# Second routing by one exact fp32 one-hot product, and expert weights awaited in three groups

## The diff under test

In `route`, the two bf16 parts of a name become one fp32 number, the name of the choice plus one, computed by GpSimd's iota before the loop. A chunk's one-hot matrices are no longer made by two wide comparisons on VectorE with products on ScalarE and GpSimd behind them, but by sixteen operations on VectorE, each a comparison with one column as its operand; eight of them multiply by the name in the same operation. TensorE's product is fp32 with 73 columns in place of bf16 with 146. The operations that put the two parts together fall away. The semaphore of the weights becomes three, for expert 0, experts 1 to 3 and experts 4 to 7. The second weights of experts 4 to 7 are loaded by SyncE in `run_experts` and no more in `route`; the block that waited for all weights is gone, and VectorE waits for its expert's group when it copies an expert's first weights.

```diff
--- before.py
+++ after.py
@@ -1658,6 +1658,10 @@
                                                  in1=flat(xs[x_at]), op0=ALU.mult, op1=ALU.add).then_inc(fin_done, 1)
 
 
+EARLY = 4
+W_GROUPS = (range(0, 1), range(1, 4), range(4, E))
+
+
 def expert_phase(nc, a):
 
     keep, weights = ExitStack(), ExitStack()
@@ -1676,7 +1680,9 @@
             e["row_of"] = sb("row_of", [P, COLS], I32)
             e["name_of"] = sb("name_of", [P, COLS], I32)
             e["dest_of"] = sb("dest_of", [P, COLS], U32)
-            e["w_loaded"] = weights.enter_context(nc.semaphore("ew_loaded"))
+            w_groups = [weights.enter_context(nc.semaphore(f"ew_of{x}")) for x in range(len(W_GROUPS))]
+            e["w_of"] = [w_groups[g] for g, xs in enumerate(W_GROUPS) for x in xs]
+            e["w_through"] = weights.enter_context(nc.semaphore("ew_through"))
             route(nc, e)
             run_experts(nc, e)
         combine(nc, e)
@@ -1714,44 +1720,30 @@
         past = sb("r_past", [P, COLS, E]); ended = sb("r_ended", [P, COLS])
         n8 = [sb(f"r_n8_{k}", [P, E]) for k in range(4)]; n8i = sb("r_n8i", [P, E], I32)
 
-        lane_b = sb("r_lane_b", [P, P], BF16); tile_b = sb("r_tile_b", [P, COLS], BF16); lane_1 = sb("r_lane_1", [P, 1])
-        code_i = sb("r_code_i", [P, TILES], I32); code = [sb(f"r_code{j}", [P, TILES]) for j in range(TOPK)]
-        slot_i = sb("r_slot_i", [P, TILES], I32); tile_at = sb("r_tile_at", [P, TILES], BF16); row_at = sb("r_row_at", [P, TILES], BF16)
+        code_i = [sb(f"r_code_i{j}", [P, TILES], I32) for j in range(TOPK)]; code = [sb(f"r_code{j}", [P, TILES]) for j in range(TOPK)]
+        slot_i = sb("r_slot_i", [P, TILES], I32); tile_at = sb("r_tile_at", [P, TILES]); row_at = sb("r_row_at", [P, TILES])
         CHUNK = 8
         PARTS = TILES // CHUNK
-        row_hot = [sb(f"r_row_hot{k}", [P, CHUNK, P], BF16) for k in two]; tile_hot = [sb(f"r_tile_hot{k}", [P, CHUNK, COLS], BF16) for k in two]
-
-        parts_at = [sb(f"r_parts_at{k}", [P, CHUNK, 2, COLS], BF16) for k in two]
-        named = sb("r_named", [P, 2, COLS]); code_at = sb("r_code_at", [P, COLS], I32); group = sb("r_group", [P, COLS]); dest = sb("r_dest", [P, COLS]); spare_i = sb("r_spare_i", [P, 1], I32); spare_row = sb("r_spare_row", [P, 1])
+        row_hot = [sb(f"r_row_hot{k}", [P, CHUNK, P]) for k in two]; name_at = [sb(f"r_name_at{k}", [P, CHUNK, COLS]) for k in two]
+        named = sb("r_named", [P, COLS]); dest = sb("r_dest", [P, COLS]); spare_i = sb("r_spare_i", [P, 1], I32); spare_row = sb("r_spare_row", [P, 1])
         rank_ps, count_ps, name_ps, bup_ps = ps("r_rank_ps"), ps("r_count_ps"), ps("r_name_ps"), ps("r_bup_ps")
         consts, step, bup_loaded, bup_turned = sem("r_consts"), sem("r_step"), sem("r_bup_loaded"), sem("r_bup_turned")
         shares_ready = sem("r_shares_ready")
-        hot_ready, ranked, rows_hot, tiles_hot, lanes_put, codes_put, slots_named, lg_ready, lg_exp = (
-            sem(f"r_{n}") for n in ("hot_ready", "ranked", "rows_hot", "tiles_hot", "lanes_put", "codes_put", "slots_named", "lg_ready", "lg_exp"))
+        hot_ready, ranked, names_put, slots_named, lg_ready, lg_exp = (
+            sem(f"r_{n}") for n in ("hot_ready", "ranked", "names_put", "slots_named", "lg_ready", "lg_exp"))
 
         with nc.Block() as block:
             @block.gpsimd
             def _(pool):
                 pool.iota(spare_i[:, :], pattern=[[1, 1]], base=B * T, channel_multiplier=1).then_inc(consts, 1)
-                pool.iota(code_i[:, :], pattern=[[TOPK, TILES]], base=0, channel_multiplier=0).then_inc(consts, 1)
-                pool.tensor_copy(lane_b[:, :], lane_f[:, :]).then_inc(consts, 1)
-                pool.tensor_copy(tile_b[:, :], tile_f[:, :]).then_inc(consts, 1)
-                pool.wait_ge(consts, 4)
+                for j in range(TOPK):
+                    pool.iota(code_i[j][:, :].rearrange("p (b t) -> p b t", t=NT), pattern=[[T * TOPK, B], [TOPK, NT]], base=1 + j, channel_multiplier=NT * TOPK).then_inc(consts, 1)
+                pool.wait_ge(consts, 3)
                 pool.tensor_copy(spare_row[:, :], spare_i[:, :]).then_inc(consts, 1)
-                pool.tensor_copy(code[0][:, :], code_i[:, :]).then_inc(consts, 1)
-                pool.wait_ge(consts, 6)
-                pool.tensor_scalar(lane_1[:, :], spare_row[:, :], float(1 - B * T), None, ALU.add).then_inc(consts, 1)
-                pool.tensor_scalar(code[1][:, :], code[0][:, :], 1.0, None, ALU.add).then_inc(consts, 1)
-                pool.wait_ge(consts, 8)
+                for j in range(TOPK):
+                    pool.tensor_copy(code[j][:, :], code_i[j][:, :]).then_inc(consts, 1)
                 pool.wait_ge(shares_ready, 1)
                 pool.dma_start(a["share_d"].rearrange("(b p r) n -> p b (r n)", b=B, p=P), share_of[:, :, :].rearrange("p (b t) k -> p b (t k)", b=B)).then_inc(a["share_stored"], 16)
-                for k in range(TOPK * PARTS):
-                    j, part = divmod(k, PARTS)
-                    codes = code[j][:, part * CHUNK:(part + 1) * CHUNK].unsqueeze(2).broadcast_to([P, CHUNK, COLS])
-                    if k >= 2:
-                        pool.wait_ge(slots_named, k - 1)
-                    pool.wait_ge(tiles_hot, k + 1)
-                    pool.tensor_tensor(parts_at[k % 2][:, :, 1, :], tile_hot[k % 2][:, :, :], codes, ALU.mult).then_inc(codes_put, 1)
 
             @block.scalar
             def _(act):
@@ -1759,22 +1751,16 @@
                 act.activation(pr[:, :, :].rearrange("p a b -> p (a b)"), z8[0][:, :, :].rearrange("p a b -> p (a b)"), ACT.Exp).then_inc(lg_exp, 1)
                 for x in range(E):
                     for c in range(DC):
-                        act.dma_start(a["wup"][:, c, x, :], a["w_up"][x, c * P:(c + 1) * P, :]).then_inc(a["w_loaded"], 16)
+                        act.dma_start(a["wup"][:, c, x, :], a["w_up"][x, c * P:(c + 1) * P, :]).then_inc(a["w_of"][x], 16)
                 act.wait_ge(bup_turned, 1)
                 act.activation(a["bup"][:, :, :].rearrange("p e f -> p (e f)"), bup_ps[:, 0:E * FC], ACT.Copy)
-                act.wait_ge(consts, 8)
-                for k in range(TOPK * PARTS):
-                    if k >= 2:
-                        act.wait_ge(slots_named, k - 1)
-                    act.wait_ge(tiles_hot, k + 1)
-                    act.activation(parts_at[k % 2][:, :, 0, :], tile_hot[k % 2][:, :, :], ACT.Copy, scale=lane_1[:, 0:1]).then_inc(lanes_put, 1)
 
             @block.sync
             def _(sp):
                 sp.dma_start(bup_rows[:, :], a["b_up"].rearrange("e (f p) -> (e f) p", p=P)).then_inc(bup_loaded, 16)
-                sp.dma_start(a["bdn"][:, :, :].rearrange("p e f -> p (e f)"), a["b_down"].rearrange("e f -> (e f)").partition_broadcast(P)).then_inc(a["w_loaded"], 16)
-                for x in range(E):
-                    sp.dma_start(a["wdn"][:, x, :, :], a["w_down"][x].rearrange("(f p) n -> p f n", p=P)).then_inc(a["w_loaded"], 16)
+                sp.dma_start(a["bdn"][:, :, :].rearrange("p e f -> p (e f)"), a["b_down"].rearrange("e f -> (e f)").partition_broadcast(P)).then_inc(a["w_of"][0], 16)
+                for x in range(EARLY):
+                    sp.dma_start(a["wdn"][:, x, :, :], a["w_down"][x].rearrange("(f p) n -> p f n", p=P)).then_inc(a["w_of"][x], 16)
 
             @block.tensor
             def _(pe):
@@ -1786,11 +1772,9 @@
                 pe.matmul(count_ps[:, 0:TILES * E], ones[:, :], hot, start=True, stop=True).then_inc(ranked, 1)
 
                 for k in range(TOPK * PARTS):
-                    pe.wait_ge(rows_hot, k + 1)
-                    pe.wait_ge(lanes_put, k + 1)
-                    pe.wait_ge(codes_put, k + 1)
+                    pe.wait_ge(names_put, k + 1)
                     for t in range(CHUNK):
-                        last = pe.matmul(name_ps[:, 0:2 * COLS], row_hot[k % 2][:, t, :], parts_at[k % 2][:, t, :, :].rearrange("p a c -> p (a c)"),
+                        last = pe.matmul(name_ps[:, 0:COLS], row_hot[k % 2][:, t, :], name_at[k % 2][:, t, :],
                                          start=k == 0 and t == 0, stop=k == TOPK * PARTS - 1 and t == CHUNK - 1)
                     last.then_inc(slots_named, 1)
 
@@ -1864,7 +1848,7 @@
                 then(dve.tensor_tensor(full(dst), full(src), counts, ALU.subtract))
                 then(dve.tensor_tensor(full(dst), rank_ps[:, 0:TILES * E].rearrange("p (t e) -> p t e", e=E), full(dst), ALU.add))
                 then(dve.tensor_tensor(full(dst), full(dst), tall(n8[3][:, :]), ALU.add))
-                dve.wait_ge(consts, 8)
+                dve.wait_ge(consts, 6)
                 for j in range(TOPK):
                     then(dve.tensor_tensor(full(src), full(dst), full(z8[1 + j]), ALU.mult))
                     then(dve.tensor_reduce(z1[j][:, :], full(src), AX.X, ALU.add))
@@ -1876,26 +1860,20 @@
```

(50 more changed lines are left out.)

## The computation

```python
probs = jax.nn.softmax(h @ wg, axis=-1)
topv, topi = jax.lax.top_k(probs, K)              # K = 2
topv = topv / topv.sum(-1, keepdims=True)
w = (topv[..., None] * jax.nn.one_hot(topi, E, dtype=h.dtype)).sum(-2)
h1 = jax.nn.gelu(jnp.einsum('bsd,edf->ebsf', h, w1) + bb1[:, None, None, :])
y = jnp.einsum('ebsf,efd->ebsd', h1, w2) + bb2[:, None, None, :]
moe = jnp.einsum('ebsd,bse->bsd', y, w)
return layernorm(h + moe, g2, b2)
```

## Baseline

| | before |
|---|---|
| time, median of 3 runs | 2382.41 us (2381.87 to 2386.33) |
| profiled execution, time | 2382.76 us |
| profiled execution, span on the core | 2381.0 us |
| TensorE busy | 2115.8 us (89%) |
| VectorE busy | 1580.9 us (66%) |
| ScalarE busy | 1379.6 us (58%) |
| GpSimd busy | 1308.5 us (55%) |
| mean granted clock | 0.965 |

### Profiler output for the unedited kernel

The page is one execution under the profiler, slowest core; times in us unless marked ns, Lnnn a source line. Parts: engine busy times, 40 slices in busy tenths (PEclk is TensorE's granted clock), DMA queues, the critical chain, the costliest instruction groups (busy, mean ns, idle before and its releaser), DMA issues. The chain is left out here.

```text
span 2381.0 us, 53208 instructions
## 1 busy us (share of the span) xinstructions
PE 2115.8 (89%) x17514; PEld 1544.4 (65%) x17515; DVE 1580.9 (66%) x4064; ACT 1379.6 (58%) x2463; POOL 1308.5 (55%) x2193
## 2 busy tenths in 40 slices
PE   2788898898999999999999999999927999999990
PEld 1355556665666655666666666767626999999990
DVE  4688876974345787777777767887774444444445
ACT  3588886654555877777777787777811222222222
POOL 5555615557776552333333257888834555665563
PEclk9999999999999999999999999999958999999995
DMA  6877946654655775566555556556373422222224
GB/s 174 203 197 189 223 106 177 143 131 130 167 156 140 196 182 120 133 144 147 137 145 125 122 124 140 146 145 150 82 256 86 106 37 35 35 38 37 36 35 148
DMA packets 227041, 311.02 MB, mean 131 GB/s; under 512 B 30142, under 2 KB 163224, under 8 KB 220570
## 3 DMA queue, kind: packets, MB, share of 16 engines
q1 hardware_dynamic: 197450, 259.17, 43.9%
q0 software_dynamic: 22864, 36.66, 7.8%
q10 hardware_dynamic: 6528, 12.58, 1.5%
HBM read 206.67 MB, written 102.56 MB: 130 GB/s over the span
## 5 line engine op out<-in xcount | busy, mean ns | idle before, releaser
L1628 DVE TENSOR_REDUCE mx<-s_ps 128x2 f32<-128x512 f32 (+1 forms) x1024 | 661.4, 684 | 205.1 <-PE s_ps L1187 118.3
L1310 ACT ACTIVATE ex<-t_ps 128x512 f32<-128x512 f32 (+1 forms) x1280 | 680.0, 581 | 147.9 <-PE t_ps L1216 119.5
L1216 PE MATMUL t_ps<-qs,ks 123*128 123x256 bf16 x2048 | 350.1, 276 | 6.7 <-ACT ex L1310 4.1
L1239 PE MATMUL pv_ps<-ex,va 128*17 128x256 f32 (+1 forms) x5120 | 329.9, 375 | 2.1 <-ACT ex L1310 1.5
L2027 PEld LDWEIGHTS x_up_ps<-x_rows_t,x_wnow 128*128 128x128 f32 x2272 | 266.2, 193 | 5.3 <-issue 0.9
L2027 PE MATMUL x_up_ps<-x_rows_t,x_wnow 128*128 128x128 f32 x2272 | 266.9, 276 | 1.1 <-DVE x_pre L2090 0.7
L2037 PE MATMUL x_y_ps<-wdn,x_act 128*128 x1136 | 257.1, 379 | 1.2 <-DVE x_y L2101 1.2
L1216 PEld LDWEIGHTS t_ps<-qs,ks 123*128 123x128 bf16 x2048 | 178.1, 98 | 121.1 <-ACT ex L1310 37.8
L1304 ACT ACTIVATE qs<-tr_ps 27x2048 bf16<-27x2048 bf16 x128 | 239.2, 1869 | 20.3 <-PE tr_ps L1200 17.1
L2037 PEld LDWEIGHTS x_y_ps<-wdn,x_act 128*128 128x128 f32 x1136 | 210.3, 190 | 27.2 <-issue 1.6
L2057 ACT ACTIVATE x_rows_t<-x_rt_ps 128x256 f32<-128x256 f32 x72 | 27.6, 383 | 339.4 <-PE x_rt_ps L2016 339.4
(11 more groups left out here) (326 smaller groups left out, 4023.0 us busy)
## 6 DMA issues: line engine op xcount, KB each, us to landing
q_parts<-pq SPq DMA_DIRECT2D x128, 192.0 KB
qs<-q_parts SPq DMA_DIRECT2D x64, 384.0 KB, 5.1
qs<-q_parts SPq DMA_DIRECT2D x192, 128.0 KB, 5.9
k_parts<-pk SPq DMA_DIRECT2D x96, 192.0 KB
ks<-k_parts SPq DMA_DIRECT2D x96, 192.0 KB
ks<-k_parts SPq DMA_DIRECT2D x288, 64.0 KB
ks<-ctx_k_parts SPq DMA_DIRECT2D x64, 192.0 KB
ks<-ctx_k_parts SPq DMA_DIRECT2D x192, 64.0 KB
```

What stands on the lines that cost most here:

```text
L1216: last = pe.matmul(dst[:, t * T:(t + 1) * T], key[0:ROWS, h, t * P:(t + 1) * P], qs[q_at][0:ROWS, h, :], start=True, stop=True)
L1239: last = pe.matmul(pv_ps[i * VS:i * VS + VW, q0:T], val[:, t, k * QH + i, :], e, start=r == 0 and t == 0, stop=r == srcs - 1 and t == NT - ...
L1310: act.activation(ex[:, n % EXPS, 0:w], t_ps[n % 2][:, 0:w], ACT.Exp).then_inc(t_read, 1)
L1628: dve.tensor_reduce(dst, s_ps[n % S_BANKS][:, :].rearrange("p (a b) -> p a b", a=dst.shape[-1]), AX.X, ALU.max).then_inc(s_read, 1)
```

## Timing with the edit

The kernel needs nearly the same time, 0.33% more.

The changed kernel takes 2392.53 us (median of 26 runs, 2380.7 to 2400.05) against 2384.59 us before (27 runs beside it): a ratio of 1.0033, 95% interval 1.0024 to 1.0042, about 8 us slower. Its profiled execution took 2391.26 us, with a span of 2389.4 us.

A forecast was written before the change was run, and what follows sets the result against it. Routing, no longer the expert weights, was taken to decide when the experts begin. An experts' start nearly unchanged (-0.4 us) plus 3 us from the late loads gave about +3 us: 2385.5 us, range 2379 to 2392.

The forecast's parts named there:

- Within 0.2%: Whole kernel: time stays within 0.2% of before, chance 0.6; faster by over 0.2% had 0.09, slower 0.31.
- I put the loop at 30 us: Routing loop, first comparison to copy of the product: 30 us, 4 longer than the 25.7 before.
- the second choice's slots: Routing loop on VectorE: 1.7 us on top of 24.3 us for 128 small operations.
- The clock: TensorE in the loop: 3.7 us per chunk against VectorE's 3.0, until continuous work raises the 1.2 GHz clock.
- 190 ns an operation: VectorE in the loop: 190 ns each for comparisons of 128 and 73 columns, pipelined, 24.3 us for 128.
- The tables behind the loop get shorter: Behind the routing loop: five small operations fewer give back 1.2 us.
- The weights are no longer the last wait: Between routing and experts: weights, the last wait by 3.5 us, stop being so as 4 MB move behind routing.
- The late loads delay the first tile by about 3 us: Experts' start: four 1 MB loads, issued in 6 us, share DMA with first gathers; weight copies start some 3 us later.
- The sum: Routing to experts and first tile: -0.4 + 3, about +3 us for the whole kernel.
- -0.4: Experts' start after routing: begins at 1797.5 in place of 1797.9, nearly what it was.

The follow-up runs named there:

- second comparison: The unaltered changed kernel run once more on its neighbour's chip, against the kernel before: 2391.83 us (8 runs), ratio 1.0047.

## Looking back

### Why the prediction was wrong: the loop was put 4 us too short

2385.5 us was forecast, 3 us slower, with a range of 2379 to 2392; the changed kernel takes 2392.5 us, 0.33% slower. The direction was right, the size less than half, and the median lies just above the range. "Within 0.2%" had the largest chance and did not come.

**The main cause is the longer loop that names the slots.** It takes 34.0 us in the trace, 25.7 before. With the new routing alone, and the weights loaded and awaited as before, the kernel is already 1.0033 times as slow (interval 1.0020 to 1.0046), and the stretch from the routing's start to the experts' first product is 3.8 us longer: a part of the longer loop then runs while the kernel would have waited for the weights anyway. With the moved loads alone the stretch is unchanged (59.0 against 59.1 us), and the ratio 1.0010 (0.9996 to 1.0024). Both together make it 6.7 us longer, 2.9 more than the new routing alone. These 2.9 us are shown in the traces only, not in the medians.

**Step that failed: "I put the loop at 30 us".** It was added up from 3.0 us a chunk for VectorE, 1.7 us for the second choice's slots, and 3.7 us a chunk for TensorE's product, which was expected to drop below VectorE's pace when the clock rises. How much of the 30 us was left for the product is not said.
- *The clock.* A chunk of eight fp32 products was sized well: one follows the other every 3.63 us. But the clock never rose. It is granted at 0.50 (1.2 GHz) in all four windows of the loop, with TensorE busy for all but 0.02 us of them. So the product sets the pace to the end. With both matrices in bf16 a chunk takes TensorE 0.67 us, VectorE sets the pace, and the loop takes 29.9 us: 4.1 of the 34.0 us are the fp32 product's. The prediction's own terms with the product at 3.7 us throughout would give about 32.9 us (3.0 for the first chunk, 14.8 for four products, 0.3 of waiting at the turn, 14.8), an estimate from its numbers and the order of the trace.
- *VectorE.* It was reckoned at 190 ns an operation. A comparison of 128 columns and one of 73 take 0.42 us together when they follow each other, 3.38 us a chunk, and the second choice's slots 2.0 us: 29.0 us in all where 26.0 were forecast. In the loop as it ran, this shows in the first chunk and in the wait at the turn (1.70 us). Even where VectorE alone sets the pace, the loop is 4.2 us longer than with the wide comparisons of before, which took 2.77 us a chunk, with ScalarE and GpSimd doing the rest beside them. Those were themselves not at their best: the wide comparison of 584 columns took 1.72 us while GpSimd multiplied and 0.77 us in the first chunk of each half, when it did not. A wide comparison without GpSimd's product beside it was not run.

The product's time hardly depends on its columns: with 73 it takes 0.44 us, and the fp32 products with 8 columns ahead of the routing take 0.46 us at the same clock. The weight loads are busy for 6.9 of 7.1 us, so the product is most likely bound by them. The Trainium skill (TensorE: Matmul & The Clock Gate, Weight-path perf modes — Fast Weight Load (FWL) and DoubleRow) says that the fast weight load is on only for 128 weights of another type than fp32. The trace agrees as far as it goes: sixteen fp32 products have 6.90 us of weight loads, eight in bf16 0.50.

**The tables behind the loop get shorter: right.** 1.2 us was forecast, 1.3 measured (2.6 to 1.3 us).

**The weights are no longer the last wait: right.** Between the last table and the experts' first step there were 4.4 us, now 0.7. But not all of it could be won: with the weights loaded as before, the new routing ends so late that only 1.4 us are left there.

**The late loads delay the first tile by about 3 us: right in size, only half right in its cause.** The prediction named two effects of the four late loads: the first tile's weight copies start late, and the first gathers share the DMA engines with them. SyncE's loads did hold up VectorE's weight copies, to 1809.74 us. But the copies were not last: the first product waited for its gathered rows until 1811.62. It started 7.0 us after the gather's issue; with the four loads issued three tiles later, 3.4 us. So sharing the DMA engines costs 3.6 us there. The Trainium skill (DMA: Bandwidth & Descriptors, Issuing engines are not separate DMA queues) says that transfers of all issuing engines run on the same 16 DMA engines. The trace agrees: the engines are full from about 1805 us on. With the loads issued later, no gain shows in the whole time (ratio 1.0033, 1.0017 to 1.0048), though one of 3.6 us is not excluded: other gathers met them, and TensorE waited 1.43 and 1.73 us for rows.

**The sum.** From the routing's start to the experts' first product: +8.3 loop, -1.3 tables, -3.8 wait for the weights, +3.6 first rows, together +6.8 us (6.7 between the rounded sums), where the prediction has +4, -1.2, about -3.2 (the three give its -0.4) and +3. From the first product to the end the profile shows 0.9 less. These 5.9 us lie in the interval of the ratio, 1.0024 to 1.0042 (5.7 to 10.0 us). 4 of the missing us are the loop.

**What stays open.** Counted from the routing's start to the end of the span, the traces show less than the medians in three comparisons: for the changed kernel 5.9 us against 7.9, in its second comparison 6.3 to 7.0 against 9.9 (ratio 1.0047, 1.0029 to 1.0066), for the new routing alone 4.0 against 7.5 (1.0020 to 1.0046). With the late loads issued later both show 7 us. The values of the traces lie within the intervals or up to 0.8 us below them, so the rest may be noise. The kernel before with its semaphores merged and nothing else changed came out at 1.0003 (0.9991 to 1.0016), which shows no bias but doesn't exclude one of this size. Nor does the attention ahead show it: it runs the same instructions and ends within 1738 to 1746 us in all profiles, in no order that follows the change.

### What to carry to other kernels

Sixteen small operations with a column operand do not replace two wide ones for free: here a chunk every 3.38 us against every 2.77, and the helpers that were dropped had been working beside VectorE. An fp32 one-hot product gets no cheaper with fewer columns here (0.46 us with 8, 0.44 with 73, at 1.2 GHz), and it costs far more than one in bf16: 3.6 us against 0.67 for eight. Price it at the lower clock unless rows of the same kind of work show the higher one. A load moved off the critical wait isn't gone: look which small transfers it will run beside. Here it was the first gather, which took back all that the move gave beside the old routing, and more beside the new one, where little waiting was left to save.

### What the runs showed of the hardware that was not expected

TensorE's granted clock stayed at 0.50 over all 34 us of the loop, while the profile has the engine busy for 14.4 us at a time but for one pause of 0.16 us. The same clock rises with the experts' first products, which are fp32 too, also of 128x128 weights, with 128 columns. Windows of the kernel before (length, then busy us and counts of TensorE, of its weight loads, of VectorE, ScalarE and GpSimd, then granted clock, DMA share, GB/s):

```profile
1803.50:1805.50 2.00, 1.99 (x9) 2.00 (x10) 0.00 (x0) 0.00 (x0) 1.17 (x2) 0.50 0.23 66
1805.50:1807.50 2.00, 2.00 (x14) 2.00 (x13) 0.23 (x1) 0.00 (x0) 0.97 (x1) 0.67 0.22 66
1807.50:1809.50 2.00, 1.63 (x15) 1.39 (x13) 0.91 (x2) 0.33 (x1) 0.18 (x1) 1.00 0.01 0
```

The clock is at 2.4 GHz from 1807.5 on. In the changed kernel it rises in the same place, with the experts' first products: 0.50 up to 1816, 0.86 from 1816 to 1818, 1.00 behind it. The Trainium skill (TensorE: Matmul & The Clock Gate, Part 1: The HAM clock gate) says that the clock is set by how busy the engine has been recently. That agrees with the rise at the experts' products; in the loop, where TensorE shows as busy too, the clock did not rise, and there the measurement decides. What keeps it down there no run here shows.
